# Gates times biases of the experts in high and low parts, the gates turned twice side by side, and another order of the end and of the first block

## The edit

The product of gates and biases is done with fp32r parts: the biases' high part stands in rows 0 to 7 of `bias` and their low part in rows 8 to 15, the gates are written twice side by side so that one transpose gives 16 rows, and ScalarE's high and VectorE's new low part of the turned gates (`gT_hi`, `gT_lo`) take two products for each half of the tokens. The parts of the biases are made once, around units 10 to 20, with a move by DMA between partitions. The turned gates now lie in the weights' buffer of the last queries, and the last projection of values and `base` wait for the low part (`gT_ready`). In the first block the projection of queries and keys comes ahead of that of the values on all engines. The end has another order on TensorE, ScalarE and VectorE. The diff, without the declarations of semaphores:

```diff
           4: (("v", 0, 48), ("v", 1, 49), ("qk", 0, 50), ("qk", 1, 51), ("qk", 2, 52), ("qk", 3, 53), ("o", 0, 54), ("o", 1, 55))}
 
 SHARES_ACT = (0, 1, 2, 3)
-GATE_STEPS = 14
+GATE_STEPS = 15
 
 LOGITS_AT = {58: 0, 62: 1}
 WARM = 5
...
     temb = sb("temb", [TD, B], F32)
     ones = sb("ones", [TD, P], F32)
     gate_w = sb("gate_w", [P, CB, E], F32)
-    expert_b = sb("expert_b", [E, C], F32)
+
+    expert_b = sb("expert_b", [2 * E, C], F32)
+    bias_lo = sb("bias_lo", [E, C], F32)
+    bias = sb("bias", [2 * E, C], F32R)
     identf = sb("identf", [P, P], F32)
     negmask = sb("negmask", [P, 2, P], F32)
     iota = sb("iota", [P, E], F32)
...
     gw1 = sb("gw1", [P, TT], F32)
     gw2 = sb("gw2", [P, TT], F32)
     gsec = sb("gsec", [P, TT, E], F32)
-    gates = sb("gates", [P, B, TT, E], F32)
+
+    gates_two = sb("gates_two", [P, B, TT, 2, E], F32)
+    gates = gates_two[:, :, :, 0]
+
+    gT_hi = w_hi[0:2 * E, (GROUPS - 1) % 2, SLOT_Q, 0, 0:T]
+    gT_lo = w_lo[0:E, (GROUPS - 1) % 2, SLOT_Q, 0, 0:T]
     acc = fT
 
     def ps(name):
...
     psE = [psQK[0], psQK[1], psS[0], psS[1]]
 
     psB = psV
-    psG = psV[0:E, 0:T]
+    psG = psV[0:2 * E, 0:T]
     psL = psT[:, 3 * P:3 * P + TT * E]
     ts = psO[:, 0:B]
 
...
     gT_done, gT_copied, based, base_added = (sem(n) for n in ("gT_done", "gT_copied", "based", "base_added"))
     expert_done, expert_half, expert_read, stored = (sem(n) for n in ("expert_done", "expert_half", "expert_read", "stored"))
-    gatesT = tiles[0:E, 0, XD:XN + 1].rearrange("e i c n -> e (i c) n")
 
     def cols(t, b):
         return t[:, b]
...
         load_o(1)
         load_x(2, 4, in_x23)
         sp.dma_start(gate_w[:], ap["gate_w"]).then_inc(in_late, 16)
-        sp.dma_start(expert_b[:], ap["expert_b"]).then_inc(in_late, 16)
+        sp.dma_start(expert_b[0:E], ap["expert_b"]).then_inc(in_late, 16)
         for g in range(2, GROUPS + 1):
             load_v(g)
             load_qk(g)
             load_o(g)
+            if g == 2:
+                sp.wait_ge(bias_low, 1)
+                sp.dma_start(expert_b[E:2 * E], bias_lo[:]).then_inc(bias_moved, 16)
         for b in range(B):
             for t in range(TT):
                 sp.wait_ge(expert_read, 8 * b + 6 + t + 1)
...
             act.activation(gexp[:], gap[:], ACT.Exp).then_inc(gate_soft, 1)
 
         def gates_copy(b):
+            if b == 0:
+                act.wait_ge(qk_done, UNITS)
+
             act.wait_ge(gT_done, b + 1)
-            act.activation(gatesT[:, b], psG, ACT.Copy).then_inc(gT_copied, 1)
+            act.activation(gT_hi, psG, ACT.Copy).then_inc(gT_copied, 1)
+
+        def bias_high_part():
+            act.wait_ge(in_late, 32)
+            act.activation(bias[0:E], expert_b[0:E], ACT.Copy).then_inc(bias_high, 1)
+
+        def bias_both():
+            act.wait_ge(bias_moved, 16)
+            act.activation(bias[:], expert_b[:], ACT.Copy).then_inc(bias_high, 1)
 
         def qk_high(u):
             act.wait_ge(qk_done, u + 1)
...
         for g, places in REFILL.items():
             for kind, part, u in places:
                 at(u, "E", refill, kind, g, part)
+        at(10, "E", bias_high_part)
+        at(20, "E", bias_both)
         at(57, "E", tanh, 0)
         at(58, "E", y2_high, 0)
         at(60, "E", gate_exp, 0)
...
             if u >= 2:
                 pT_high(u - 2)
             exps(u)
-            if 1 <= h <= TT:
+            if 1 <= h <= TT and i > 0:
                 v_high(i, h - 1)
             do(u, "M")
             if u + 2 < UNITS:
                 qk_high(u + 2)
+            if 1 <= h <= TT and i == 0:
+                v_high(i, h - 1)
             if u >= 3:
                 z_high(u - 3)
             shares(u)
             do(u, "E")
+        pT_high(UNITS - 2)
         z_high(UNITS - 3)
-        pT_high(UNITS - 2)
         gate_exp(1)
+        pT_high(UNITS - 1)
         tanh(2)
         z_high(UNITS - 2)
-        pT_high(UNITS - 1)
         z_high(UNITS - 1)
         y2_high(2)
         gates_copy(1)
         tanh(3)
         base_copy(1)
+        y2_high(3)
         gate_exp(2)
-        y2_high(3)
         gates_copy(2)
+        gate_exp(3)
         base_copy(2)
-        gate_exp(3)
         gates_copy(3)
         base_copy(3)
 
...
             for t in range(TT):
                 dve.tensor_scalar(gates[:, b, t], iota[:], bestf[:, t, 0:1], gw1[:, t:t + 1], ALU.is_equal, ALU.mult).then_inc(gate_step, 1)
                 dve.tensor_scalar(gsec[:, t], iota[:], bestf[:, t, 1:2], gw2[:, t:t + 1], ALU.is_equal, ALU.mult).then_inc(gate_step, 1)
+            dve.wait_ge(gate_step, n + GATE_STEPS - 1)
+            dve.tensor_tensor(gates_two[:, b, :, 1], gates[:, b], gsec[:], ALU.add).then_inc(gate_step, 1)
             dve.wait_ge(gate_step, n + GATE_STEPS)
             dve.tensor_tensor(gates[:, b], gates[:, b], gsec[:], ALU.add).then_inc(gates_done, 1)
+
+        def gT_low(b):
+            dve.wait_ge(gT_copied, b + 1)
+            dve.tensor_tensor(gT_lo, psG[0:E], gT_hi[0:E].bitcast(F32), ALU.subtract).then_inc(gT_ready, 1)
+
+        def bias_low_part():
+            dve.wait_ge(bias_high, 1)
+            dve.tensor_tensor(bias_lo[:], expert_b[0:E], bias[0:E].bitcast(F32), ALU.subtract).then_inc(bias_low, 1)
 
         def add_experts(j):
             b, slot, t = j // 8, j // TT % 4, j % TT
...
             rests(1)
 
         at(10, "M", late_rests)
+        at(12, "M", bias_low_part)
         for i in range(len(BLOCKS) - 2):
             at(GH * (i + 2) + 1, "M", add_output, i)
         at(58, "M", y2_last, 0)
         at(60, "M", gate_first, 0)
         at(61, "M", gate_last, 0)
+        at(62, "M", gT_low, 0)
         at(62, "M", y2_last, 1)
         at(63, "E", add_experts, 0)
 
...
             do(u, "M")
             reciprocals(u)
             i, h = u // GH, u % GH
-            if 1 <= h <= TT:
+            if 1 <= h <= TT and i > 0:
                 v_low(i, h - 1)
             if u + 2 < UNITS:
                 qk_low(u + 2)
+            if 1 <= h <= TT and i == 0:
+                v_low(i, h - 1)
             if u >= 3:
                 z_low(u - 3)
             do(u, "E")
+
+        pT_low(UNITS - 2)
         z_low(UNITS - 3)
-        pT_low(UNITS - 2)
         gate_first(1)
         add_experts(1)
         add_output(14)
+        add_experts(2)
+        pT_low(UNITS - 1)
+        gate_last(1)
         z_low(UNITS - 2)
-        pT_low(UNITS - 1)
-        add_experts(2)
-        gate_last(1)
         y2_last(2)
+        add_experts(3)
         z_low(UNITS - 1)
-        add_experts(3)
-        add_experts(4)
+        gT_low(1)
+        for j in range(4, 7):
+            add_experts(j)
         add_output(15)
-        add_experts(5)
+        y2_last(3)
         gate_first(2)
-        add_experts(6)
-        y2_last(3)
-        gate_last(2)
         add_experts(7)
         add_experts(8)
+        gate_last(2)
+        add_experts(9)
+        add_experts(10)
         gate_first(3)
-        add_experts(9)
+        add_experts(11)
+        gT_low(2)
         gate_last(3)
-        for j in range(10, 8 * B):
+        for j in range(12, 16):
+            add_experts(j)
+        gT_low(3)
+        for j in range(16, 8 * B):
             add_experts(j)
 
     @block.tensor
...
             y_waits(b)
             pe.wait_ge(v_ready, TT * i + t)
             if TT * i + t == TT * len(BLOCKS) - 1:
-                pe.wait_ge(gT_copied, 1)
+                pe.wait_ge(gT_ready, 1)
             for c in range(CB):
                 ins = project_v_half(i, t, c)
             ins.then_inc(v_done, 1)
...
             else:
                 pe.wait_ge(v_ready, TT * len(BLOCKS) - 1)
             for t in range(TT):
-                ins = pe.transpose(psG[:, t * P:(t + 1) * P], gates[:, b, t], identf[:])
+                ins = pe.transpose(psG[:, t * P:(t + 1) * P], gates_two[:, b, t].rearrange("p a e -> p (a e)"), identf[:])
             ins.then_inc(gT_done, 1)
 
         def base(b):
...
             else:
                 pe.wait_ge(v_ready, TT * len(BLOCKS))
             pe.wait_ge(x_added, 13 + b)
-            pe.wait_ge(gT_copied, b + 1)
+            pe.wait_ge(gT_ready, b + 1)
+            if b == 0:
+                pe.wait_ge(bias_high, 2)
             for t in range(TT):
                 for c in range(CB):
                     pe.matmul(psB[:, t * C + c * P:t * C + (c + 1) * P], xT[:, b, c, t * P:(t + 1) * P], identf[:],
                               start=t == 0 and c == 0, stop=False, is_transpose=True)
             for t in range(TT):
-                ins = pe.matmul(psB[:, t * C:(t + 1) * C], gatesT[:, b, t * P:(t + 1) * P], expert_b[:],
-                                start=False, stop=t == TT - 1)
+                tokens = slice(t * P, (t + 1) * P)
+                pe.matmul(psB[:, t * C:(t + 1) * C], gT_hi[:, tokens], bias[:], start=False, stop=False)
```

(21 more changed lines are left out.)

## The computation

```python
x = x + attn(cond(x, f, f, w1, u1, cond_512), W_K, W_Q, W_V, W_O)   # scan, then causal attention
xf = cond2(x, f, f, w2, u2, cond_512)                               # scan, times a sigmoid of x
logits = jnp.einsum('td,ed->te', xf, gate_w)
top_w, top_i = jax.lax.top_k(logits, 2)
top_w = softmax(top_w)
gates = zeros((T, 8)).at[arange(T)[:, None], top_i].set(top_w)
y = jnp.einsum('td,edo->eto', xf, expert_w) + expert_b[:, None, :]
out = x + jnp.einsum('te,eto->to', gates, y)                        # here: + gates @ expert_b apart
```

## The kernel as it stood

| | |
|---|---|
| time, median of 3 runs | 381.71 us (381.62 to 381.79) |
| time of the profiled execution | 381.94 us |
| its span | 380.1 us |
| granted clock of TensorE, mean | 0.982 |
| busy: PE (TensorE) | 351.5 us, 92% |
| busy: DVE (VectorE) | 317.6 us, 84% |
| busy: ACT (ScalarE) | 255.8 us, 67% |
| busy: POOL (GpSimd) | 212.3 us, 56% |

### Its profile

How to read it: one execution, slowest core, us unless ns; L and a number is a source line. 1 busy time by engine, 2 the same in 40 slices (tenths; PEclk the granted TensorE clock), 3 DMA queues, 4 the chain that set the end, 5 groups by cost and what they waited for, 6 DMA issues and landing times.

```text
span 380.1 us, 7412 instructions
## 1 busy us (share of the span) xinstructions
PE 351.5 (92%) x2404; PEld 323.6 (85%) x2404; DVE 317.6 (84%) x883; ACT 255.8 (67%) x685; POOL 212.3 (56%) x223
## 2 busy tenths in 40 slices
PE   0897789999999999999999999999999998798997
PEld 0686679999999999899999999999999886685785
DVE  4979899999898988999899989998676747476576
ACT  5678888788778878877987889787877643210100
POOL 1865677864647669767857966886744341210000
PEclk9998899999999999999999999999999999898999
DMA  5660130100000000130100041000000000000000
GB/s 170 243 252 3 55 112 0 58 3 0 2 0 3 2 0 2 55 114 2 55 2 1 3 166 57 3 1 2 0 3 2 1 0 2 0 29 1 28 29 28
DMA packets 4597, 14.12 MB, mean 37 GB/s; under 512 B 840, under 2 KB 1872, under 8 KB 3920
## 3 DMA queue, kind: packets, MB, share of 16 engines
q1 hardware_dynamic: 4336, 13.65, 10.6%
q10 hardware_dynamic: 224, 0.01, 0.0%
HBM read 12.60 MB, written 1.05 MB: 36 GB/s over the span
## 4 chain that ended last, share of the span: by engine, by line
PE 67%; DVE 25%; issue 4%; ACT 3%; DMA 1%; DVEq 0%; ACTq 0%
PE psQK L900 7%; PE psQK L902 7%; PE psQK L901 7%; PE psT L970 4%; PE psO L900 4%; DVE tiles L703 3%; PE psO L902 3%; PE psO L901 3%; PE psS L900 3%; PE psS L901 3%; PE psS L902 3%; PE psV L900 3%; PE psS L956 3%; PE psZ L983 3%; PE psV L902 3%
## 5 line engine op out<-in xcount | busy, mean ns | idle before, releaser
L313 POOL TENSOR_SCALAR prob<-prob,rsum 128x256 f32<-128x256 f32 x60 | 55.7, 928 | 62.2 <-DVE rsum L738 62.2
L900 PE MATMUL psQK<-y_hi,w_hi 128*128 128x256 f32 x256 | 73.1, 286 | 1.2 <-DVE y_lo L653 1.2
L902 PE MATMUL psQK<-y_hi,w_lo 128*128 128x256 f32 x256 | 73.0, 285 | 0.0
L901 PE MATMUL psQK<-y_lo,w_hi 128*128 128x256 f32 x256 | 73.0, 285 | 0.0
L496 ACT ACTIVATE prob<-prob,ntop 128x256 f32<-128x256 f32 (+1 forms) x128 | 57.2, 449 | 23.3 <-DVE ntop L730 23.1
L319 POOL TENSOR_TENSOR z_lo<-z_lo,z_two 128x256 fp32r<-128x256 f32 x64 | 47.9, 748 | 36.0 <-DVE z_lo L756 36.0
L278 POOL TENSOR_TENSOR w_lo<-raw,w_hi 128x512 fp32r<-128x512 f32 x40 | 53.6, 1352 | 12.1 <-ACT w_hi L372 12.1
L900 PEld LDWEIGHTS psQK<-y_hi,w_hi 128*128 128x128 f32 x256 | 49.4, 193 | 3.1 <-issue 1.6
L901 PEld LDWEIGHTS psQK<-y_lo,w_hi 128*128 128x128 f32 x256 | 49.5, 194 | 1.3
L902 PEld LDWEIGHTS psQK<-y_hi,w_lo 128*128 128x128 f32 x256 | 49.5, 194 | 0.0
L742 DVE TENSOR_TENSOR qk<-psQK,qk 128x512 fp32r<-128x512 f32 x64 | 43.2, 676 | 6.0 <-ACT qk L484 6.0
(11 more groups left out here) (159 smaller groups left out, 1041.8 us busy)
## 6 DMA issues: line engine op xcount, KB each, us to landing
raw<-in_weights SPq DMA_DIRECT2D x5, 1024.0 KB, 5.2
raw<-in_weights SPq DMA_DIRECT2D x10, 512.0 KB, 4.2
out<-fT SPq DMA_DIRECT2D x8, 128.0 KB, 1.7
fT<-in_fT SPq DMA_DIRECT2D x2, 256.0 KB, 5.0
xT<-in_xT SPq DMA_DIRECT2D x2, 256.0 KB, 6.7
fT<-in_fT SPq DMA_DIRECT2D x1, 512.0 KB, 6.1
xT<-in_xT SPq DMA_DIRECT2D x1, 512.0 KB, 6.0
temb<-in_temb ACTq DMA_DIRECT2D x1, 1.0 KB, 3.4
```

The costliest lines, as they stand in the source:

```text
L313: pool.tensor_scalar(prob[:, k, P:3 * P], prob[:, k, P:3 * P], rsum[:, k, 1:2], None, ALU.mult).then_inc(shared, 1)
L900: pe.matmul(out, ah, bh, start=first and k == 0, stop=False)
L901: pe.matmul(out, ah, bl, start=False, stop=False)
L902: ins = pe.matmul(out, al, bh, start=False, stop=last and k == n - 1)
```

## A guess before measuring

From 300 us on, TensorE, busy nearly always, was taken to set the end; 6 + 2.4 + 1.5 - 1 = 8.9 us won gave 372.8 us, range 369.0 to 377.5.

## Measured

Change in run time: -2.6%.

The changed kernel takes 371.75 us, the median of 4 runs (371.61 to 371.82), beside 381.75 us for the kernel before on the same chip: ratio 0.9738, 95% interval 0.9721 to 0.9755, 10.0 us faster. The prediction was 372.8 us with a range of 369.0 to 377.5. The profiled execution has a span of 369.9 us (380.1 before) at a mean granted clock of 0.995 (0.982 before).

What follows compares the result with a forecast made beforehand.

Steps and rivals of the forecast that it cites:

- The two waits and the clock: End, from 300 us: 4.5 us of TensorE's waits and 3.1 us of clock at stake; 6 us counted as won.
- The product in parts: Gates times biases in each base: four fp32r products in 0.46 us instead of 1.07 us, four times, 2.4 us won.
- The new wait in unit 62: Last projection of values waits for the turned gates' low part, behind unit 62's maxima on VectorE: about 1 us lost.
- the parts "small and hidden": Preparing the parts of the biases: small and hidden, no time counted.
- The start: From 30 to 40 us: queries moved ahead fill part of TensorE's 2.45 us idle; with the clock, 1.5 us won.

Runs made afterwards that it cites:

- run 25: Not a label but a count: the kernel before, unchanged, was run 25 times beside the experiments and took 378.5 to 381.9 us.

## Looking back

### Why the prediction was right, and where its terms were not

**The main cause.** The change made the kernel 10.0 us faster (381.75 to 371.75 us), and the new order of the end made nearly all of that: two links of the order on ScalarE and TensorE had made TensorE wait about 2 us each, and its granted clock had dropped from 2.4 to 1.2 GHz behind each wait (products of 512 columns came every 0.43 us instead of 0.23 us). Two single moves of the order, without the rest of the change, gave 373.25 us. Of the 10.2 us that the span of the profiled executions got shorter, about 7.6 us are these two moves, 1.5 us the rest of the new order, 1.0 us the clock near the start, and nothing the product in parts. The 10.0 us are beside executions of the kernel before that all had a mean clock of 0.982; 25 others of it took 378.5 to 381.9 us, and beside the quickest of them the gain is about 7 us.

**The two waits and the clock (counted as 6 us): right mechanism, sized too small.** One was ahead of the last output product of attention, where TensorE waited for the low part of z; a turn of gates and a pair of experts put there, alone, shortened the end, from the transposes of the last unit on, by 3.8 us. The other came from the exponential of the last gates, queued on ScalarE behind a copy for which ScalarE waited 3.85 us; that exponential put ahead, alone, gave 3.7 us. Each is about the wait plus the clock behind it: 2.1 us and 0.6 us of the next wait, of which 0.3 us stayed, with 1.7 us of clock (0.66 over 5 us) are 4.1 us beside the 3.8 us measured, and 1.8 us with 1.7 us of clock (0.72 over 6 us) are 3.5 us beside 3.7 us. Together the two moves gave 7.6 us, the sum. The prediction had the 7.6 us (4.5 us of waits and 3.1 us of clock) and cut them to 6, since something of a wait would come back: only 0.3 us did, and with both moves TensorE was busy 10.00 of 10 us from 340 to 350 us and again to 360 us. The Trainium skill, page "PSUM — Partial Sum Buffer", section "Engine vs sequencer instructions", says that the queues of ScalarE, VectorE and GpSimd are strictly first in, first out; the trace agrees, with the exponential ready at 342.15 us and started at 346.13 us behind that copy.

**The rest of the new order (no term): 1.5 us.** With the plain product and all of the new order the span was 369.9 us, with the two moves alone 371.4 us. Of this, 0.8 us are two short waits of TensorE that the two moves had left, 0.5 us ahead of the last unit's transposes and 0.3 us ahead of a turn of the gates. Where the other 0.7 us come from stays open.

**The product in parts (counted as 2.4 us): wrong in its sum.** With the plain fp32 product put back and all of the new order kept, the kernel took 371.73 us, the same as the changed kernel; the parts alone in the old order took 381.09 us, ratio 1.0004 to the kernel before. In each base the product got 0.39 us shorter (1.06 to 0.67 us), not 0.6 us: the estimate halved the pace of products of 512 columns to 0.12 us, but the first product behind the transposes took 0.22 us and the step behind the last one 0.21 us. Four times 0.39 is 1.6 us, and 1.4 us are lost elsewhere by the parts (0.4 us by unit 13, 1.0 us in unit 61, next point), so that nothing measurable is left.

**The new wait in unit 62 (counted as 1 us) and the parts "small and hidden": half right.** From unit 60's transposes of probabilities to unit 61's, 0.97 us is lost against the kernel with the plain product. About 0.65 us of it lies around the new wait of 0.5 us, in which the last projection of values waits for the low part, and 0.2 us at the turn of the gates just before, whose wait grew from 0.70 to 0.92 us. So the size was right, though the wait forecast is only part of it. The preparation of the biases, which the prediction put at nothing, was not hidden: 0.40 us was lost by unit 13, around the 0.41 us that VectorE spends on their low part at 82 us. VectorE was busy 10.00 of 10 us from 82 to 92 us there, and TensorE waited 0.39 us for its low part of the values.

**The start (counted as 1.5 us, queries and keys filling TensorE's wait): 1.0 us measured in the profile, for another reason.** The wait was not filled: from 30 to 40 us TensorE was busy 5.07 us instead of 7.55 us. VectorE, busy 10.00 of 10 us there, sets the pace. What was won is a fall of the clock from 30 to 35 us (0.69 before) that did not come; a second fall, between 40 and 50 us, stands in both profiles (0.66 from 41 to 46 us before, 0.66 from 45 to 50 us after). With the old first block put back in the changed kernel, executions took 371.64, 372.54, 372.73 and 373.70 us: the first, at a mean clock of 0.995, is as quick as the new order. And the kernel before with the two moves at its end, which has the old first block, reached unit 3 at 45.51 us where its clock was 1.00 from 30 to 35 us, the changed kernel at 45.53 us. In eight executions with the new first block (the changed kernel and the one with the plain product) all lay from 371.61 to 371.82 us. So the new order of the first block wins nothing by itself; in these few executions the costly fall did not come with it, and why is not shown.

**The sum was near in part by luck:** the forecast was 6 + 2.4 + 1.5 - 1 = 8.9 us, and the profiles give 7.6 us for the waits and their clock, 0 for the product and its costs together (forecast 1.4), 1.0 us for the start, and 1.5 us for the rest of the order, for which there was no term. What was too large and what was too small or missing nearly cancelled; measured were 10.0 us.

### What to carry to other kernels

A wait of TensorE of about 2 us cost almost twice its length in the kernel before, since TensorE's clock went to half behind it (not always: behind a wait of 2.3 us in the kernel with the parts alone the clock stayed at 1.00). So look in the timeline for the one instruction that stands, ready, behind another one's wait in an in-order queue, and move that before shortening any work. A shorter product is only worth what its new producers leave: add up the instructions that it puts on the other engines, and look whether those engines set the pace where the instructions stand, since TensorE's gain is paid for there (here 1.6 us won and 1.4 us paid). Where an experiment wins a microsecond, check in the marks along the kernel that it is won where the edit acts: of the 4.8 us by which the move of the gates and a pair of experts shortened the span, 1.0 us was won near the start, which it does not touch.

### What the runs showed of the hardware

The fall of TensorE's clock behind a wait is not a fixed property of the program. The kernel before, run 25 times beside the experiments, took 378.5 to 379.3 us at a mean clock of 0.991, 379.6 to 380.9 us at 0.986 and 381.2 to 381.9 us at 0.982, with the same code and data. Seven more lay from 379.6 to 381.7 us; one of them, 381.67 us at 0.987, does not fit these groups. An estimate: a fall that loses 1.7 of 380 us takes 0.0045 off the mean clock, so 0.982 would be four falls and 0.991 two. The profile at 0.982 shows four, two near the start and two at the end (clocks of 0.69 from 30 to 35, 0.66 from 41 to 46, 0.66 from 325 to 330 and 0.72 from 348 to 354 us); which of them were missing in the quicker executions was not profiled. And the same wait of 2.82 us at 29 to 32 us was followed by a clock of 0.67 in one profile and of 1.00 in another. The Trainium skill, page "TensorE: Matmul & The Clock Gate", section "What's actually happening", says that the number of slow matmuls at the start of a kernel varies from run to run of the same kernel; the runs here show the like for a whole execution: the mean clock of one kernel lay from 0.982 to 0.991, and the falls seen lie at 30 us and later. The changed kernel, without the long waits at its end, was also steadier: 371.61 to 371.82 us in four executions.

A fall cost nothing where another engine set the pace. In the profile after, the clock was at 0.66 here:

```profile
45.00:50.00 5.00, 4.47 (x19) 4.01 (x20) 5.00 (x13) 4.25 (x14) 5.00 (x5) 0.66 0.29 62
```

The transposes of unit 4 began 1.5 us later than in the kernel with the plain product, whose clock was 1.00 in these 5 us (51.44 against 49.91 us), and those of unit 5 only 0.06 us later (55.77 against 55.71 us): VectorE, busy 5.00 of 5 us, had been the limit.
